# SyncE fetches the source rows of six columns with 24 indices to a load, and four node chunks go ahead of the first edges

**Profile.** How to read it: one execution, slowest core, us unless ns; L and a number is a source line. 1 busy time by engine, 2 the same in 40 slices (tenths; PEclk the granted TensorE clock), 3 DMA queues, 4 the chain that set the end, 5 groups by cost and what they waited for, 6 DMA issues and landing times.

```text
span 747.6 us, 7698 instructions
## 1 busy us (share of the span) xinstructions
PE 313.8 (42%) x1873; PEld 251.4 (34%) x1873; DVE 487.7 (65%) x751; ACT 183.5 (25%) x278; POOL 562.0 (75%) x592
## 2 busy tenths in 40 slices
PE   0055558565446464745547374554213122217100
PEld 0054346454234453544436263442101111117000
DVE  4854887867685969596876777865776656662000
ACT  0312223212142333323242424312212222220000
POOL 6777777777777777777777777777777777677777
PEclk9995698695668878686969697866555555555555
DMA  1897234134131323222131212100000000000000
GB/s 36 257 258 157 69 70 124 39 99 123 14 104 34 83 55 82 57 69 69 26 84 14 69 14 69 42 10 8 8 9 9 12 12 11 10 12 13 12 12 10
DMA packets 27331, 42.33 MB, mean 57 GB/s; under 512 B 14326, under 2 KB 23779, under 8 KB 24029
## 3 DMA queue, kind: packets, MB, share of 16 engines
q1 hardware_dynamic: 6104, 32.30, 15.1%
q0 software_dynamic: 18752, 9.00, 7.9%
q10 hardware_dynamic: 2430, 0.54, 0.3%
HBM read 26.39 MB, written 16.04 MB: 57 GB/s over the span
## 4 chain that ended last, share of the span: by engine, by line
POOL 73%; issue 25%; POOLq 1%; DMA 0%; SPq 0%; DVE 0%; PE 0%
POOL ends L521 48%; POOL out_dram L585 25%; POOLq L585 1%; DMA dst_ext<-in_dst_dram 0%; SPq L458 0%; POOLq L533 0%; DVE cont L898 0%; SPq L430 0%; DVE downs L900 0%; SPq L455 0%; PE ps_te L729 0%; DVE unsorted L902 0%; POOLq L534 0%; POOLq L596 0%; POOLq L582 0%
## 5 line engine op out<-in xcount | busy, mean ns | idle before, releaser
L585 POOL DMA_INDIRECT out_dram<-ends,scat_idx x196 | 191.1, 975 | 62.4 <-issue 62.1
L521 POOL DMA_INDIRECT ends<-in_x_dram,dst_idx x196 | 186.6, 952 | 59.7 <-issue 59.7
L521 POOL DMA_INDIRECT ends<-in_x_dram,src_idx x192 | 181.7, 946 | 60.4 <-issue 57.9
L775 PE MATMUL ps_te<-ident,xce 128*128 128x128 f32 x98 | 27.5, 435 | 139.4 <-DVE xce L1080 122.6
L754 PE MATMUL ps_om<-w_blocks,htm 128*125 128x128 f32 x400 | 73.3, 310 | 0.0
L775 PEld LDWEIGHTS ps_te<-ident,xce 128*128 128x128 f32 x98 | 17.5, 217 | 146.6 <-DVE xce L1080 125.0
L754 PEld LDWEIGHTS ps_om<-w_blocks,htm 128*125 128x125 f32 x400 | 62.6, 198 | 0.0
L800 PE MATMUL ps_te<-ident,ends 128*128 128x128 f32 x49 | 15.7, 394 | 96.2 <-ACT ends L683 91.6
L741 PE MATMUL ps_tm<-ident,xcm 125*128 125x125 f32 x200 | 34.3, 299 | 46.1 <-DVE xcm L1037 35.2
L1045 DVE TENSOR_TENSOR xm<-ps_om,xm 125x512 f32<-125x512 f32 x50 | 32.6, 684 | 22.7 <-PE ps_om L754 22.7
L637 ACT ACTIVATE htm<-ps_tm 128x500 f32<-128x500 f32 x50 | 29.4, 588 | 70.4 <-PE ps_tm L741 70.4
(11 more groups left out here) (199 smaller groups left out, 824.1 us busy)
## 6 DMA issues: line engine op xcount, KB each, us to landing
xm<-in_x_dram SPq DMA_DIRECT2D x12, 896.0 KB
out_dram<-xm SPq DMA_DIRECT2D x12, 896.0 KB
ends<-in_x_dram SPq DMA_DIRECT2D x512, 0.1 KB
er<-in_edge_attr_2x_dram SPq DMA_DIRECT2D x1, 3696.0 KB
ends<-in_x_dram,dst_idx POOLq DMA_INDIRECT x196, 2.5
out_dram<-ends,scat_idx POOLq DMA_INDIRECT x196, 2.1
ends<-in_x_dram,src_idx POOLq DMA_INDIRECT x192, 2.5
er<-in_edge_attr_2x_dram SPq DMA_DIRECT2D x1, 2048.0 KB, 10.4
```

The costliest lines, as they stand in the source:

```text
L521: nc.gpsimd.indirect_dma_start(ends[:, side, j, :], None, x, bass.IndirectOffsetOnAxis(ap=idx[:, j:j + 1], axis=0)).then_inc(done, 16)
L585: nc.gpsimd.indirect_dma_start(out, bass.IndirectOffsetOnAxis(ap=idx, axis=0), of, None, bounds_check=N - 1, oob_is_err=False).then_inc(s_ ...
L775: t = nc.tensor.transpose(ps_te[:, o * EP:(o + 1) * EP], flat(xce[:, side, c + a * G:c + (a + 1) * G, :]), ident[0:EP, 0:EP])
```

**Old kernel.**

| | before |
|---|---|
| median of 3 runs (lowest to highest) | 749.14 us (748.39 to 749.42) |
| the profiled execution: its own time | 749.23 us |
| the profiled execution: its span | 747.6 us |
| GpSimd (POOL) busy | 562.0 us, 75%, 592 instructions |
| VectorE (DVE) busy | 487.7 us, 65% |
| TensorE (PE) busy | 313.8 us, 42% |
| ScalarE (ACT) busy | 183.5 us, 25% |
| mean granted TensorE clock | 0.698 of full speed |

**Reference program.**

```python
h = jnp.maximum(_layernorm(x, axis=-1), 0.0)          # rows of 32
feat_src = (h @ W2s + b2s).reshape(n, 2, 32); feat_dst = (h @ W2d + b2d).reshape(n, 2, 32)
en, ev = feat_src[src], feat_dst[dst]
e = jnp.sum(leaky_relu(en + ev, 0.2) * attn, axis=-1, keepdims=True)
alpha = softmax of e over the edges with the same dst  # segment_max, exp, segment_sum
msg = jax.nn.softmax(en * edge_attr * alpha, axis=-1)
g_sum = jnp.sum(segment_sum(msg, dst), axis=1)
out = x + (h + g_sum) @ W1 + b1
```

**Patch.** Six columns instead of four are left to SyncE (`SINGLE`), 768 rows instead of 512. Their indices are first copied to DRAM and from there into one row on one partition (`single_idx`); SyncE then reads 24 of them with each load call and issues 24 DMAs. The fetches go in 14 shares, the first ahead of the first node store, the others each behind the store and the load of a chunk as before. `MBEFORE` is 4: four node chunks go ahead of the first edge group, with three `xm` buffers as before.

```diff
-    SINGLE = 4
+    SINGLE = 6
     SINGLE0 = C - SINGLE
+    AT_ONCE = 4
@@
-    MBEFORE = 2
+    MBEFORE = 4
@@
+        single_idx = sb("single_idx", [1, EP * SINGLE], i32)
@@
+        src_single = nc.dram_tensor("src_single", [EP * SINGLE, 1], i32, kind="Internal").ap()
@@
             for m in range(1, XB):
                 move(m, True)
             load_attr(1)
+
+            sp.wait_ge(s_sorted, 1)
+            sp.wait_ge(s_src[1], 16 * IDX_DMAS[1])
+            sp.dma_start(src_single.rearrange("(p c) w -> p (c w)", c=SINGLE), src_idx[:, SINGLE0:C]).then_inc(s_single_idx, 16)
+            sp.wait_ge(s_single_idx, 16)
+            sp.dma_start(single_idx[0:1, 0:EP * SINGLE], src_single.rearrange("(a p) w -> a (p w)", a=1)).then_inc(s_single_idx, 16)
+            sp.wait_ge(s_single_idx, 32)
+
+            def fetch_rows(share):
+                for q in range(EP // AT_ONCE * share // (M + 1), EP // AT_ONCE * (share + 1) // (M + 1)):
+                    n = AT_ONCE * SINGLE
+                    _, nodes = nc.values_load_multi_w_load_instructions(
+                        single_idx[0:1, q * n:(q + 1) * n], engines=[mybir.EngineType.SP], min_val=0, max_val=N - 1,
+                        skip_runtime_bounds_check_because="src has nodes of x")
+                    for i, v in enumerate(nodes):
+                        p, j = q * AT_ONCE + i // SINGLE, SINGLE0 + i % SINGLE
+                        sp.dma_start(ends[p:p + 1, 0, j, :], x[ds(v, 1), :]).then_inc(s_single, 16)
+
+            fetch_rows(0)
             for m in range(M):
                 u, n = CHUNKS[m]
                 sp.wait_ge(s_done, u + n)
@@
                     sp.wait_ge(s_store[m % XB], 32 * (m // XB + 1))
                     move(m + XB, True)
-                if m == 0:
-                    sp.wait_ge(s_sorted, 1)
-                    sp.wait_ge(s_src[1], 16 * IDX_DMAS[1])
-                for p in range(EP * m // M, EP * (m + 1) // M):
-                    _, edges = nc.values_load_multi_w_load_instructions(
-                        src_idx[p:p + 1, SINGLE0:C], engines=[mybir.EngineType.SP], min_val=0, max_val=N - 1,
-                        skip_runtime_bounds_check_because="src has nodes of x")
-                    for j, v in enumerate(edges):
-                        sp.dma_start(ends[p:p + 1, 0, SINGLE0 + j, :], x[ds(v, 1), :]).then_inc(s_single, 16)
+                fetch_rows(m + 1)
```

More of the change, by code:

```diff
@@ L307, in gnn_kernel @@
         s_single = sem("s_single")
+        s_single_idx = sem("s_single_idx")
         s_again = sem("s_again")
```

**Forecast.** GpSimd's gathers and stores were taken to bound the kernel from start to end. Two gathers fewer save 2.5 us, the later edges are swallowed by slack: 749.1 - 2.5 = 746.6 us, range 745.6 to 754.

**Outcome.** Change in run time: +0.6%.

The changed kernel takes 753.15 us, the median of 9 runs (751.1 to 755.67), against 748.73 us for the kernel before in 9 runs beside it: ratio 1.006, 95% interval 1.0047 to 1.0072. It is slower by 0.6%. The profiled execution took 753.72 us with a span of 752.1 us, 4.5 us more than before. GpSimd is busy for 559.7 us instead of 562.0, so the two gathers did go. VectorE's busy time is the same to 1.1 us (488.8), so it has no more work than before; what is added must be waits.

A forecast was written before the change was run, and what follows sets the result against it.

The forecast's parts named there:

- The gain by two gathers fewer, 2.5 us: On GpSimd's path, two source gathers go at 1.26 us each, 2.5 us, provided every store finds its rows ready.
- The first edges near 120 us: On VectorE, the first edge group starts near 120 us instead of 73.00, as the fourth chunk's load comes later.
- SyncE keeps up: On SyncE, a load per 24 DMAs gives 0.35 us a DMA, 19 us a share of 55, so it keeps pace.
- The lag is won back, the slack swallows it: VectorE wins back part of the lag; some 30 us of slack before GpSimd wants block 1's rows should swallow it.
- the last edge group loses its wait for the fetched rows: On VectorE, the last edge group's wait until 505.06 us goes, as last shares no longer hang on the last chunk.
- The rival that the prediction named: SyncE at 0.56 us a DMA: share 31 us, last group near 555 us, time 767 us; slower had chance 0.20.

**Why the prediction was wrong.**

It forecast 746.6 us, a gain of 2.5 us; the kernel took 753.15 us, slower by 0.6%. The range, 745.6 to 754 us, holds that time, but nothing in the working led to its upper part; that is luck.

**The main cause.** GpSimd, whose gathers and stores bound the kernel, has to wait 7.55 us for the first finished rows of block 1 (the last 132 columns of edges), because VectorE's edge work is 36 us late (last edge group at 540.82 us instead of 505.06), and the larger part of that comes from node chunks that were loaded too late. SyncE issues each chunk's load behind a share of row fetches (48 or 72 rows), the first of them behind the index copies and a share too, and it then could not make up for the late start. With SyncE's order alone moved by one share, so that each load stands ahead of it, the last edge group started at 515.97 us and the kernel took 746.12 us, 0.9967 of before; in the changed kernel the ratio is 1.006. So some 25 of the 35.8 us are shown to come from the order. With four chunks ahead on the kernel before and nothing else changed, the last edge group started at 513.06 us, 8.0 us late. The other 27.8 us (540.82 - 513.06) came with SyncE's part of the change, and VectorE's own list puts 25.9 us down to late loads:

```profile
DVE ps_few L1042 <- DMA xm<-in_x_dram: 25.9, 5, 12.7
```

(This is the list of VectorE's waits in the changed kernel: total us, times, longest.) With the row fetches left out and the four chunks kept, that wait is gone too, and the kernel took 746.64 us.

**The gain by two gathers fewer, 2.5 us: right.** The first store started 2.8 us earlier, and with two node chunks ahead as before but all the rest of the change, the kernel took 745.74 us, 2.8 us less than the kernel before beside it.

**The first edges near 120 us: the number right, the reason given for it mostly not.** They started at 124.84 us, and the prediction put the delay down to the fourth chunk's load, which stands behind the index copies and the first share. With four chunks ahead on the kernel before, whose fourth load is on time, it was 120.82 us. So the later start is nearly all due to the work on two more chunks, and only 4 us of it to the late load.

**"SyncE keeps up": this step failed.** The prediction took 0.35 us for each fetched row and 19 us for an average share of 55. The trace shows 48 rows in 21.75 us and 72 in 33.24 us, 0.45 and 0.46 us a row. The trace has a record of each load call, before (L504, four indices) and after (L509, 24 indices); the three durations are shortest, median and longest, in ns:

```profile
L504 SPq TENSOR_LOAD <-src_idx x128: 548/563/1460, 67.9 to 501.8; - x128
L509 SPq TENSOR_LOAD <-single_idx x32: 1614/1679/3652, 68.7 to 503.1; - x32
```

A call for four indices takes 0.56 us and one for 24 takes 1.68 us. The first call of a share stands ahead of its first fetch, so the share of 72 has two calls within its 33.24 us, and (33.24 - 2 x 1.68) / 72 = 0.415 us a row is left for the issue. Before, the share of 40 had nine calls within its 22.35 us: (22.35 - 9 x 0.56) / 40 = 0.43 us a row. The issue is what it was, and it alone costs more than the 0.35 us that the prediction took for issue and index together. With all calls counted a row costs 0.415 + 1.68 / 24 = 0.485 us, against 0.43 + 0.56 / 4 = 0.57 us before. The load calls were only about a quarter of the price before, so fewer of them could not save a third; that could be read in the trace before the change.

With store, load and the waits between, SyncE's turn from store to store is 29.7 us with a share of 48 (122.00 to 151.73) and 41.9 us with one of 72 (151.73 to 193.63), while VectorE's early turns, with the loads on time, are 28.4 us (120.82 to 149.19 in the run with the four chunks alone). In the kernel before, VectorE's results kept SyncE waiting for 105.4 us in nine places; in the changed kernel no such wait is left. The pace alone does no harm. With the order moved by one share SyncE's turns are as long (29.4, 30.0 and 41.1 us from 99.33 to 199.86), and its lead, from the issue of a chunk's load to VectorE's start on that chunk, falls from 35.1 us at the fourth chunk to 7.1 us at the eighth, which is just enough; the changed kernel starts about 30 us later (97.66 against 67.45 us for the fourth load) and has no such lead. From the ninth chunk on VectorE's turns are longer, 38.7 us in the changed kernel (277.57 to 316.30), and no load is late. The prediction also reckoned with an average share, and the code makes none: the worst wait, 12.67 us, stands behind the share of 72. Whether the late start alone would have done harm, with a row at 0.35 us, was not run.

**"The lag is won back, the slack swallows it": right in form, wrong by a missing term.** The term that it put at nothing is the late loads of the chunks behind the fourth. The slack was read well: before, the first rows of block 1 were ready at 540.35 us and wanted near 573 us. With the four chunks alone, a lag of 47.8 us at the first edges had shrunk to 8.0 us at the last, the rows came at 549.43 us, and the time was that of before (ratio 1.0002). In the changed kernel 51.8 us shrank to only 35.8, because VectorE was put back again by late loads, 25.9 us in all; the rows came at 577.24 us, wanted at 571.2.

**That the last edge group loses its wait for the fetched rows.** The prediction's reason was that the last shares no longer hang on the last chunk. In the code they still do: the last share stands behind the last chunk's store. In the changed kernel VectorE comes so late that the wait is gone; with two chunks ahead and the rest of the change kept it grew from 2.21 to 14.66 us, which cost nothing, as GpSimd wanted the rows later still.

**The rival that the prediction named** was the right one in kind: shares that take too long, late loads, the last group at 555 us, the slack overrun by 20 us, 767 us. It was priced with 0.56 us a row. Measured were 0.45 us a row, the last group at 540.82 us and 7 us of waiting. The long shares alone were not enough for it: with two chunks ahead they did no harm. Between that rival and its own sum the prediction had worked out nothing.

**Queueing in SyncE's program.** SyncE stood from 26.90 to 66 us on the first index copy, which was issued right behind the attribute loads, and the finished first chunk's store stood behind that wait and the first share until 92.32 us (54.44 us in the run with the order moved, where the same copy, issued at 68.32 us, kept SyncE waiting for only 5.6 us). The Trainium skill, DMA: Bandwidth & Descriptors, "Anatomy of one DMA — SWDGE (gpsimd) path", says that a semaphore wait is taken by the issuing sequencer before dispatch and never by the DMA engines. This trace agrees for SyncE: it stood 38.8 us on the wait for that copy and issued nothing meanwhile, so that what stood behind the wait in its program was late too, though its own data were ready. How much of the late loads is due to the index copies, and how much to the first share alone, was not tried apart.

**What to carry to other kernels.**

An engine that only issues DMAs has a critical path of its own: add up its turn (store, wait, load, and the filler work between) and hold it against the turn of the engine that it feeds, with the largest share and not the average one. Before a part of a price is cut, read that part by itself: here the records of the load calls come to a quarter of the price, and the prediction wanted to save a third with fewer calls. Put what feeds others ahead of filler work whose deadline is far; one share's shift gave 7 us here with the same DMAs. And two parts of a change that each fit into the slack may overrun it together. The last edge group was 8.0 us late with the four chunks ahead alone and 11.5 us with SyncE's part alone, but 35.8 us with both, more than the sum: the one part took the room in which the other was harmless.

**What the runs showed of the hardware that was not expected.**

Reading 24 indices into SyncE's registers with one call took 1.68 us, against 0.56 us for four (medians of 32 and 128 records): three times the time for six times the indices, so the price is neither one latency nor in proportion. Issuing a fetched row took 0.415 us (worked out above), while the records of its three instructions add up to 37 + 29 + 224 = 290 ns; the rest lies between the records. So the longer calls took the cost of a row, with all calls counted, from 0.57 us only to 0.485 us.
